# One column mask in six on ScalarE instead of one in twelve, and another order of the histogram's VectorE work and of the zeroing DMAs

### What is the reference?

```python
x = x + _L0_gnn_ref(xn, edge_index, edge_type_8, ...) + _L0_mix_ref(xn[None], ...)[0]
...
for r in range(weight.shape[0]):          # 8 relations
    mask = (edge_type == r).astype(x.dtype)
    sums = jax.ops.segment_sum(msgs * mask[:, None], dst, num_segments=n)
    cnt = jax.ops.segment_sum(mask, dst, num_segments=n)
    mean = sums / jnp.maximum(cnt, 1.0)[:, None]
    out = out + mean @ weight[r]
```

### What does the change do?

ScalarE makes the mask of each sixth chunk (5, 11, 17, ...), 40 of 240, instead of each twelfth, 20 of 240; VectorE makes the other 200 instead of 220. VectorE's order within a pair of chunks is written anew, and the wait of an add for the add before it stands as a wait of its own ahead of the instruction, instead of on the instruction. Of the 19 zeroing DMAs 5 instead of 8 stand in the first burst, then two instead of one behind each weight load, so that the last stands four loads earlier than before.

```diff
--- before.py
+++ after.py
@@ -957,9 +957,9 @@
 
         if c >= NHOT:
             ALE.wait_ge(S("hi_pe"), c - NHOT + 1)
-        off = col_off[c // 12 % 2]
+        off = col_off[c // 6 % 2]
         ALE.activation(off[:], col_key[:], ACT.Abs, scale=-1.0, bias=slot_col[:, c:c + 1]).then_inc(S("hi_act"), 1)
-        ALE.wait_ge(S("hi_act"), c // 12 * 2 + 1)
+        ALE.wait_ge(S("hi_act"), c // 6 * 2 + 1)
         ALE.activation(hot_col[c % NHOT][:], off[:], ACT.Relu, scale=-1.0, bias=ones[:, 0:1]).then_inc(S("hi_act"), 1)
 
     def hist_copy(g):
@@ -980,11 +980,10 @@
     def hist_add(c, start):
 
         DVE.wait_ge(S("hi_main"), c // 2 + 1)
+        if c:
+            DVE.wait_ge(S("hi_add"), c)
         o = adj[:, bass.ds(start, SPLIT)]
-        add = DVE.tensor_tensor(o, o, counts[c // 2 % 4][:, c % 2, :], ALU.add)
-        if c:
-            add.wait_op(S("hi_add"), c, "sem-ge")
-        add.then_inc(S("hi_add"), 1)
+        DVE.tensor_tensor(o, o, counts[c // 2 % 4][:, c % 2, :], ALU.add).then_inc(S("hi_add"), 1)
 
     def hist_pe(g):
 
@@ -994,10 +993,10 @@
             PE.wait_ge(S("bank_free"), (SC0 + SC_GROUPS + 1) * T)
         for j in range(2):
             c = 2 * g + j
-            if c % 12 == 11:
-                PE.wait_ge(S("hi_act"), c // 12 * 2 + 2)
-            if c % 12 != 11:
-                PE.wait_ge(S("hi_dve"), c + 1 - (c + 1) // 12)
+            if c % 6 == 5:
+                PE.wait_ge(S("hi_act"), c // 6 * 2 + 2)
+            if c % 6 != 5:
+                PE.wait_ge(S("hi_dve"), c + 1 - (c + 1) // 6)
             PE.matmul(ps[0:P, pair_bank(g) + j, 0:SPLIT], hot_row[c // 4 % NROWS][:, 0:P, c % 4], hot_col[c % NHOT][:],
                       start=True, stop=True).then_inc(S("hi_pe"), 1)
 
@@ -1047,24 +1046,21 @@
         def columns(s):
             return [(s * sc_per + j, j) for j in range(sc_per) if s * sc_per + j < EC]
 
-        def zero_counts(i):
-            SP.dma_start(adj[:].bitcast(F32)[:, i * ZERO_RUN:(i + 1) * ZERO_RUN], zeros[:]).then_inc(S("ld_bt"), 16)
-
-        EARLY = ZERO // ZERO_RUN - 11
+        zeroed = 0
         for c in range(SC0 * KT, (SC0 + SC_GROUPS) * KT):
             load_chunk(c, c % NSL, (L0_ORDER[c // KT] - c // KT) * KT)
             if c == LAST_AHEAD:
                 wait(SP, mk_zeros)
                 wait(SP, mk_ranked)
-                for i in range(EARLY):
-                    zero_counts(i)
-            if c > LAST_AHEAD:
-                zero_counts(EARLY + c - LAST_AHEAD - 1)
+            for _ in range(0 if c < LAST_AHEAD else 5 if c == LAST_AHEAD else 2):
+                if zeroed < ZERO // ZERO_RUN:
+                    SP.dma_start(adj[:].bitcast(F32)[:, zeroed * ZERO_RUN:(zeroed + 1) * ZERO_RUN],
+                                 zeros[:]).then_inc(S("ld_bt"), 16)
+                    zeroed += 1
+        assert zeroed == ZERO // ZERO_RUN
         for g in TURNED0:
             for s in range(KT):
                 load_block(g * KT + s, s, L0_ORDER[g] * KT, s)
-                if g == TURNED0[0] and s < 3:
-                    zero_counts(EARLY + 8 + s)
         for c in range(C_REL, C_REL + AHEAD):
             load_chunk(c, c % NSL, KT * G_PROJ)
 
@@ -1163,12 +1159,12 @@
             dense(h + HI0, hist_step(h))
         ALE.wait_ge(S("ld_bt"), 16 + 16 * (ZERO // ZERO_RUN))
         wait(ALE, mk_slots)
-        for c in range(11, LEAD_HOT, 12):
+        for c in range(5, LEAD_HOT, 6):
             hist_hot_act(c)
         for h in range(HI_GROUPS):
             for n in range(per):
                 ahead = 2 * (h * per + n) + 1 + LEAD_HOT
-                if ahead % 12 == 11 and ahead < NCHUNK:
+                if ahead % 6 == 5 and ahead < NCHUNK:
                     hist_hot_act(ahead)
                 if chunk_at(h, n):
                     split_act(chunk_at(h, n))
@@ -1185,20 +1181,21 @@
         starts = dict(enumerate(hist_starts(0)))
         for h in range(HI_GROUPS):
             for n in range(per):
-                for c in (2 * (h * per + n), 2 * (h * per + n) + 1):
-                    hist_add(c, starts[c])
-                    ahead = c + LEAD_HOT
-                    if ahead < NCHUNK:
-                        if ahead % 4 == 0:
-                            hist_row(ahead)
-                        if ahead % 12 < 4:
-                            hist_hot(ahead)
-                        if ahead % 12 > 4:
-                            hist_hot(ahead - 1)
-                    if c % STARTS == 0 and c + STARTS < NCHUNK:
-                        starts.update(zip(range(c + STARTS, c + 2 * STARTS), hist_starts(c + STARTS)))
-                    if c % 2 == 0 and chunk_at(h, n):
-                        split_dve(chunk_at(h, n))
+                c = 2 * (h * per + n)
+                ahead = c + LEAD_HOT
+                by_act = ahead % 6 == 4
+                hist_add(c, starts[c])
+                if ahead % 4 == 0 and ahead < NCHUNK:
+                    hist_row(ahead)
+                if ahead < NCHUNK and not by_act:
+                    hist_hot(ahead)
+                if c % STARTS == 0 and c + STARTS < NCHUNK:
+                    starts.update(zip(range(c + STARTS, c + 2 * STARTS), hist_starts(c + STARTS)))
+                if chunk_at(h, n):
+                    split_dve(chunk_at(h, n))
+                hist_add(c + 1, starts[c + 1])
+                if ahead < NCHUNK:
+                    hist_hot(ahead if by_act else ahead + 1)
 
     dense_to_pre(G_PRE0, B_PRE0, beside)
```

### What did one profiled run look like?

The page is one execution under the profiler, slowest core; times in us unless marked ns, Lnnn a source line. Parts: engine busy times, 40 slices in busy tenths (PEclk is TensorE's granted clock), DMA queues, the critical chain, the costliest instruction groups (busy, mean ns, idle before and its releaser), DMA issues.

```text
span 1827.3 us, 27442 instructions
## 1 busy us (share of the span) xinstructions
PE 1738.4 (95%) x9548; PEld 1438.4 (79%) x9548; DVE 989.4 (54%) x2498; ACT 461.8 (25%) x888; POOL 712.6 (39%) x613
## 2 busy tenths in 40 slices
PE   6998999999999999999999999846999999999999
PEld 4775699978777777878787877634999888879987
DVE  6997999972625454452526386877613234352311
ACT  3327788930101011010101154433000000111100
POOL 3100010036363544536453544000785551446862
PEclk9999999999999999999999999858999999999999
DMA  4435333243131212122233532110454350113322
GB/s 132 142 115 163 124 109 94 94 129 94 47 97 38 87 40 80 52 68 69 63 89 122 168 113 86 28 48 7 131 183 142 103 155 25 47 47 126 91 72 67
DMA packets 132122, 168.42 MB, mean 92 GB/s; under 512 B 14383, under 2 KB 75963, under 8 KB 131767
## 3 DMA queue, kind: packets, MB, share of 16 engines
q1 hardware_dynamic: 104213, 128.21, 23.6%
q10 hardware_dynamic: 21730, 22.51, 3.8%
q0 software_dynamic: 6080, 16.40, 2.9%
HBM read 135.51 MB, written 25.30 MB: 88 GB/s over the span
## 4 chain that ended last, share of the span: by engine, by line
PE 81%; DVE 10%; DMA 3%; ACT 2%; DVEq 2%; issue 2%; POOL 1%; SPq 1%; ACTq 0%
PE ps L363 21%; PE ps L364 21%; PE ps L365 21%; PE ps L1406 9%; DMA w_stage<-in_stream 2%; PE ps L1001 1%; DVE w_lo L314 1%; PE ps L1371 1%; PE ps L923 1%; DVE key_start L869 1%; POOL w_lo L272 1%; PE ps L1326 1%; SPq L1051 1%; DMA nat<-in_x 1%; DVE scan L784 1%
## 5 line engine op out<-in xcount | busy, mean ns | idle before, releaser
L363 PE MATMUL ps<-w_hi,xt_hi 128*125 128x512 f32 x1320 | 539.4, 409 | 12.1 <-DVE xt_lo L552 3.5
L252 POOL TENSOR_TENSOR w_hi<-w_stage,zero 128x512 fp32r<-128x512 f32 x258 | 278.1, 1078 | 680.0 <-PE ps L365 650.8
L364 PE MATMUL ps<-w_lo,xt_hi 128*125 128x512 f32 x1320 | 523.6, 397 | 0.0
L365 PE MATMUL ps<-w_hi,xt_lo 128*125 128x512 f32 x1320 | 522.0, 395 | 0.0
L255 POOL TENSOR_TENSOR w_lo<-w_stage,w_hi 128x512 fp32r<-128x512 f32 x258 | 351.2, 1361 | 20.2
L363 PEld LDWEIGHTS ps<-w_hi,xt_hi 128*125 128x125 f32 x1320 | 247.0, 187 | 70.9 <-DVE xt_lo L552 4.3
L365 PEld LDWEIGHTS ps<-w_hi,xt_lo 128*125 128x125 f32 x1320 | 246.4, 187 | 63.3
L364 PEld LDWEIGHTS ps<-w_lo,xt_hi 128*125 128x125 f32 x1320 | 246.6, 187 | 53.4
L363 PE MATMUL ps<-xt_hi,w_hi 128*128 128x314 f32 x736 | 240.9, 327 | 0.8 <-DVE ring L2612 0.7
L365 PE MATMUL ps<-xt_hi,w_lo 128*128 128x314 f32 x736 | 226.0, 307 | 0.0
L364 PE MATMUL ps<-xt_lo,w_hi 128*128 128x314 f32 x736 | 225.8, 307 | 0.0
(11 more groups left out here) (433 smaller groups left out, 2178.5 us busy)
## 6 DMA issues: line engine op xcount, KB each, us to landing
w_stage<-in_stream SPq DMA_DIRECT2D x374, 256.0 KB, 2.7
pre<-ring POOLq DMA_DIRECT2D x30, 250.0 KB, 5.6
adj<-zeros SPq DMA_DIRECT2D x19, 321.8 KB
a_qt<-pre_t SPq DMA_DIRECT2D x18, 312.5 KB, 3.8
a_qt<-pre_t ACTq DMA_DIRECT2D x14, 312.5 KB
pre_t<-ring_t POOLq DMA_DIRECT2D x12, 312.5 KB, 3.1
pre_t<-ring_t ACTq DMA_DIRECT2D x12, 312.5 KB
a_vx<-pre SPq DMA_DIRECT2D x9, 312.5 KB
```

Of the source, the lines that this page charges most:

```text
L252: POOL.tensor_tensor(w_hi[:, q, :], w_stage[:, q % NST, :], zero[:].to_broadcast([128, 512]), ALU.add).then_inc(S("hi_done"), 1)
L363: PE.matmul(dst, l_hi, r_hi, start=first, stop=False)
L364: PE.matmul(dst, l_hi, r_lo, start=False, stop=False)
L365: return PE.matmul(dst, l_lo, r_hi, start=False, stop=last)
```

### What were the times without the change?

| | |
|---|---|
| time, median of 3 runs | 1829.14 us (1828.82 to 1830.95) |
| the profiled execution's own time | 1828.82 us |
| its span (first to last instruction) | 1827.3 us |
| TensorE busy | 1738.4 us (95%) |
| VectorE busy | 989.4 us (54%) |
| ScalarE busy | 461.8 us (25%) |
| GpSimd busy | 712.6 us (39%) |
| mean granted TensorE clock | 0.979 of full |

### Faster or slower?

The edit cost 1.1% of the run time.

The changed kernel takes 1848.83 us (median of 4 runs, 1846.58 to 1850.19) against 1828.98 us for the kernel before on the same chip: a ratio of 1.0106, 95% interval 1.0089 to 1.0125. That is 20 us slower.

A forecast was written before the change was run, and what follows sets the result against it. It took the histogram stage as bound by TensorE and VectorE (143 of 144 us busy), the scatter stage as held by a weight chunk. Zeroing minus 5 us, masks plus 5 us, add's wait zero: 1829 us, between 1823 and 1840.

The forecast's parts named there:

- The add's wait I take to cost the same in either form.: Histogram stage, VectorE's adds: waiting ahead of the instruction costs the same as waiting on it, so zero us.
- strongest way to end slower: Histogram stage: the add's wait holds VectorE's queue, 0.55 for 0.44 us, 16 us more, 1845 us; chance of slower 0.32.
- The zeroing order: Scatter stage: five zeroing DMAs in the burst instead of eight, then two behind each later load, together minus 5 us.
- The first half: Scatter stage: 1 MB less ahead of the weight chunk, some 6 us, so ScalarE's 5.5 us wait should go.
- The second half: Scatter stage: 5.9 us of traffic per chunk against one every 4.9 us, but loaded four ahead, so little comes back.
- The masks on ScalarE: Histogram stage: 20 more masks fill ScalarE, copies come late and TensorE waits, plus 5 us.
- The 20 masks: Histogram stage: 1.05 us of ScalarE's time each with the overlap, 21 us, against 20 us of idle time.
- the fullest engine: Histogram stage: ScalarE, busy for 124 of 144 us before, becomes busier than TensorE and VectorE.

### Why the kernel got slower, and where the prediction was wrong

**The main cause.** VectorE counts edges by adding 240 times to a table, and each add must wait for the one before. That wait used to sit on the add. The change writes it ahead of the add, and in the compiled program it becomes an instruction of its own in VectorE's queue, with the instruction that works out the add's address behind it. The address is then worked out only once the previous add has ended: the wait instruction runs 0.04 us behind that end, the address instruction 0.11 us and the add 0.20 us. In the kernel before, with nothing between two adds, the address is worked out while the first still runs, and the second starts 0.03 us behind its end. A column mask between two adds takes the distance from start to start to 0.44 us in any case, which leaves 0.13 us behind the end; the new form makes it 0.52 us. That is 0.08 us on about 150 of the 240 chunks, those that have neither a row mask nor a weight split beside them: 12 us. With this one edit alone the kernel before took 1846.02 us, 14 us more (ratio 1.0077, 1.0057 to 1.0097), and its histogram stage grew from 139.6 to 153.6 us. With it undone in the changed kernel 13.9 us of the 20 came back by the ratios; the profiles put it at 11.0 us there, from the first product to the end of the last add. The order of the waits shows the mechanism: with the same instructions, but the late wait on the address instruction in place of the one ahead of it, the kernel took 5.7 us more than before in place of 14.

The Trainium skill, "Perfetto Trace Analysis", draws this in its section on per-engine timelines: a VectorE instruction with a wait is pushed to a wait queue and the sequencer is free to decode the next one, while for an instruction that the sequencer handles alone the sequencer itself waits and fetches nothing until it is done. By that, the wait on the add lets the address be worked out in advance, and the wait ahead of it doesn't. The trace agrees: in the first form the address instruction ran 0.01 us after the start of the add before and the next add 0.03 us behind its end; in the second it ran 0.11 us and the next add 0.20 us behind the end.

The forecast was no change, 1829 us, with a range of 1823 to 1840 us; the measured 1848.83 us lies above all of it.

**The step that failed: "The add's wait I take to cost the same in either form."** This is the term that the forecast of no change hung on. It was put at zero without a reason and measured 14 us. The trace before had the evidence: in another stage, from 386 to 400 us, VectorE stood idle for 0.22 to 0.23 us each time that a wait instruction and a register instruction lay between an operation and the next one that needed it. The prediction used just this idle time for its strongest way to end slower, a wait that holds VectorE's queue: 0.55 us from add to add, 16 us more, 1845 us. Measured were 0.52 us and, with the wait's form changed alone, 14 us. The mechanism had been named and priced well, but as the rival and not as the forecast. That 1845 us also lies near the 1848.83 us of the whole change is in part chance, as it counts the masks and the zeroing as zero together, and they measured 4.4 us. The form of a wait was taken to be style, when it says which instruction of the queue is held.

**The zeroing order: minus 5 us forecast, plus 2.0 us measured** (with it alone the ratio was 1.0011, 0.9997 to 1.0025, so no gain; the profiles show 1.4 us or more of loss ahead of the first histogram product in each of the three kernels that have it). The first half was right: with five zeroings in the burst instead of eight, the 5.5 us that ScalarE waited at 160 us for a weight chunk went, and TensorE was busy for all of the 5 us from 160 to 165. The second half failed, that the chunks are loaded four ahead and so little of it comes back. The prediction's own numbers say otherwise. The burst had already used up the lead, as ScalarE had to wait, and the 6 us taken out of it leave half a microsecond beyond the 5.5 us of that wait; from there 5.9 us of traffic for each chunk against 4.9 us of work fall behind by 1 us for each of the seven chunks that follow. It was more: from 161.27 to 186.71 us the changed kernel's weight loads were issued 6.4 us apart, and the kernel before needed one every 4.9 us. In the changed kernel ScalarE waited for weights three times, 6.4 us in all, the longest at 196.69 and 204.89 us. The bytes in the queue are the same in either order; the wait only moved.

**The masks on ScalarE: plus 5 us forecast, plus 2.4 us measured** (masks and VectorE's order alone: ratio 1.0013, 1.0000 to 1.0026). The direction held and the size was twice what the time shows. Two steps on the way missed. The 20 masks were put at 21 us of ScalarE's time and took 16.0 us (its busy time rose from 461.8 to 477.8 us). And ScalarE did not become the fullest engine: with this part alone the histogram stage grew by 4.2 us to 143.8 us, of which ScalarE was busy for 136.9, VectorE for 138.7 and TensorE for 141.9 us. The copies did come late: TensorE's waits for them rose from 0.7 to 1.8 us, VectorE's from 0.3 to 3.4 us.

The sum of the parts is 14.1 + 2.4 + 2.0 = 18.5 us, against 19.4 us by the ratio 1.0106. That they fit so well is in part chance: in the histogram stage the parts overlap. It grew by 14.0 us with the slow wait alone, by 4.2 us with the masks and the order alone, and by only 12.5 us in the changed kernel, which has both. With the slow adds in place the masks on ScalarE thus cost that stage nothing that shows; why was not isolated.

### What carries over to other kernels?

Where an operation waits for the one before it on its own engine and has an address from a register, put that late wait on the operation itself, and let the waits that are long satisfied stand ahead in the queue; here that was worth 14 us of 1829. Look in the compiled program at which instruction holds which wait, and in the timeline at start-to-start distances: durations and busy time of the add were the same in the fast and the slow kernel. Before moving transfers forward in a shared queue, add up bytes per step against the step's time over all steps, from the lead that is left when the transfers begin; a lead of a few chunks only puts the wait off.

### What did the runs show of the hardware?

The distance from the end of an add to the start of the next that waits for it was 0.03 us with the wait on the add, 0.13 us with the wait on the address instruction ahead of it, and 0.20 us with the wait on an instruction ahead of both. The middle form cost 3 us in the whole kernel with the two waits changed places (the late one ahead of the add, the one for the copy on it) and 5.7 us with both ahead of the add; the last cost 14 us. With one column mask between two adds the distance from start to start was 0.44 us in the first form, 0.45 us in the middle one and 0.52 us in the last: the mask hid a delay of 0.13 us and not one of 0.20 us.

TensorE's granted clock fell around its waits for ScalarE, which was waiting for weights. In the kernel before, TensorE had waited 5.0 us until 166 us, and from 165 to 170 us the granted clock (the third value from the end) was 0.51, near its lower level of 1.2 GHz:

```profile
165.00:170.00 5.00, 3.56 (x11) 2.08 (x12) 3.87 (x20) 4.00 (x11) 0.00 (x0) 0.51 0.55 183
```

With the zeroing alone in its new order it was 0.84 to 0.91 of full from 180 to 210 us. In the histogram stage, where TensorE's single waits were at most 1.0 us, it stayed at 1.00 in all kernels.
